# Loads and scan sums put in another order in a two-layer recurrent kernel

## What was changed

It moves the loads of the small constants from ScalarE's queue to SyncE's, behind the first four x tiles and ahead of W1; moves two x tiles of block 1 behind W1, and their statistics into slot 2 of block 0; makes four low masks of W1 on ScalarE ahead of the first block in place of eight. In a slot of stage B VectorE does the log decay sums before the gate product. In C the 16 loads of gate and up (first half) are issued one per chunk normalised; in D each load of the second half, of the down weights and of the output weights waits for a count of finished tiles. The waits on the residual's stores at the head of C go, for VectorE and ScalarE. Every chunk of the scan has five gate-and-up tiles beside it in place of five and six in turn, and 29 are left behind the scan in place of 13.

```diff
--- before.py
+++ after.py
@@ -323,7 +323,7 @@
         return [8 * b + k for k in h if 0 <= b < NB]
 
 
-    def act_load(e):
+    def sp_const(e):
         for o, i in ((bcol[:, 0:8], b_inT), (bcol[:, 8:16], b_aT), (par[:, 0:8], a_parT),
                      (b1s[:], b1c), (gam[:], gam_c), (bet[:], bet_c),
                      (dsk[:], bass.AP(Dsk.tensor, 0, [[0, 128], [1, 8]])), (bz[:], binz),
@@ -398,12 +398,12 @@
 
     def sp_a(e):
         sp_a_load(e, 0, range(4))
+        sp_const(e)
         for j in range(16):
             fg, dc = j // 4, 2 * (j % 4)
-            if j == 10:
-                sp_a_load(e, 1, (2, 3))
             e.dma_start(out=wbp[j][:], in_=W1T[dc * 128:(dc + 2) * 128, fg * 1024:(fg + 1) * 1024].rearrange(
                 "(q i) f -> i q f", q=2)).then_inc(d_wb[j], 16)
+        sp_a_load(e, 1, (2, 3))
         sp_a_load(e, 1, (0, 1))
         for b in range(NB):
             for u in range(16):
@@ -593,8 +593,6 @@
         for j in range(16):
             if 1 <= j <= 8:
                 dve_a_gates(e, 0, j - 1)
-            if j == 13:
-                dve_a_stats(e, 1, (2, 3), 0)
             e.tensor_reduce(acc[:, 2 * j:2 * j + 1], wbig[2 * j], axis=AX.X, op=ALU.add,
                             apply_absolute_value=True)._wait_ge(d_wb[j], 16).then_inc(dve_abs, 1)
         e.wait_ge(dve_abs, 16)
@@ -611,6 +609,7 @@
                     for k in w1_late(u):
                         dve_a_w1(e, k)
                     if u == 2:
+                        dve_a_stats(e, 1, (2, 3), 0)
                         dve_a_stats(e, 1, (0, 1), 2)
                     if u == 3:
                         dve_a_apply(e, 1)
@@ -680,13 +679,13 @@
             e.activation(jnk[j % 2][:], wbig[k], AF.Abs,
                          accum_out=acc[:, k:k + 1], saturate=False)._wait_ge(d_wb[j], 16).then_inc(act_abs, 1)
         e.wait_ge(dve_thr, 2)
-        for k in (k for k in LOW if k < 16):
+        for k in (k for k in LOW if k < 8):
             act_a_lt(e, k)
         for b in range(NB):
             for u in range(16):
                 Q = 8 * (b - 8) + u // 2
                 if b == 0:
-                    for k in (k for k in LOW if k // 4 == 4 + u):
+                    for k in (k for k in LOW if k // 4 == 2 + u):
                         act_a_lt(e, k)
                 if u % 2 == 0 and Q >= -9:
                     act_b_rec(e, Q)
@@ -841,14 +840,10 @@
         pe_b_trans(e, 63)
 
     def dve_b_rec(e, Q):
-        for n in heads_3(Q):
-            b, k = n // 8, n % 8
-            S = sv[b % 2][:, k, :]
-            e.wait_ge(d_sv[k // 4], 16 * (b + 1))
-            e.tensor_mul(S, S, gv[k])._wait_ge(act_r2, 8 * (n // 4) + 5 + n % 4).then_inc(dve_r3, 1)
-            e.tensor_scalar_add(S, S, 1e-7)._wait_ge(dve_r3, 3 * n + 1).then_inc(dve_r3, 1)
-            init = 0.0 if b == 0 else sv[(b - 1) % 2][:, k, 511:512]
-            e.tensor_tensor_scan(S, rd[k][:], S, init, op0=ALU.mult, op1=ALU.add)._wait_ge(dve_r3, 3 * n + 2).then_inc(dve_r3, 1)
+        dve_b_1(e, Q)
+        dve_b_32(e, Q)
+
+    def dve_b_1(e, Q):
         for n in heads_1(Q):
             b, k = n // 8, n % 8
             i = e.tensor_copy(cl[:, 0:2], car[:, k, :])
@@ -860,6 +855,16 @@
                                  op1=ALU.min)._wait_ge(dve_r1, 4 * n + 1).then_inc(dve_r1, 1)
             e.tensor_sub(rd[k][:], cl[:, 1:513], cl[:, 0:512])._wait_ge(dve_r1, 4 * n + 2).then_inc(dve_r1, 1)
             e.tensor_copy(car[:, k, :], cl[:, 512:514]).then_inc(dve_r1, 1)
+
+    def dve_b_32(e, Q):
+        for n in heads_3(Q):
+            b, k = n // 8, n % 8
+            S = sv[b % 2][:, k, :]
+            e.wait_ge(d_sv[k // 4], 16 * (b + 1))
+            e.tensor_mul(S, S, gv[k])._wait_ge(act_r2, 8 * (n // 4) + 5 + n % 4).then_inc(dve_r3, 1)
+            e.tensor_scalar_add(S, S, 1e-7)._wait_ge(dve_r3, 3 * n + 1).then_inc(dve_r3, 1)
+            init = 0.0 if b == 0 else sv[(b - 1) % 2][:, k, 511:512]
+            e.tensor_tensor_scan(S, rd[k][:], S, init, op0=ALU.mult, op1=ALU.add)._wait_ge(dve_r3, 3 * n + 2).then_inc(dve_r3, 1)
         for n in heads_2(Q):
             G = gv[n % 8]
             e.tensor_scalar_min(G, G, 1.0 - 1e-5)._wait_ge(act_r1, 8 * (n // 4) + n % 4 + 1).then_inc(dve_r2, 1)
@@ -871,9 +876,11 @@
 
     def dve_b(e):
         for Q in range(66):
+            if Q < 64:
+                dve_b_1(e, Q)
             dve_b_gs(e, Q - 2)
             if Q < 64:
-                dve_b_rec(e, Q)
+                dve_b_32(e, Q)
             if Q in (60, 61, 62, 63):
                 dve_c_xt(e, Q - 60)
             if Q in (58, 59, 60, 61):
@@ -1012,11 +1019,12 @@
 
     def pool_c_prog(e):
         e.wait_ge(pe_svt, 64)
-        for i in range(8):
-            e.dma_start(out=wg1[i][:], in_=wgT[i * 128:(i + 1) * 128, 0:1536]).then_inc(d_gu, 16)
-            e.dma_start(out=wu1[i][:], in_=wuT[i * 128:(i + 1) * 128, 0:1536]).then_inc(d_gu, 16)
         for n in range(4, NC):
             pool_c_r(e, n)
+            i = n - 6
+            if 0 <= i < 16:
+                w, W = ((wg1, wgT), (wu1, wuT))[i % 2]
+                e.dma_start(out=w[i // 2][:], in_=W[i // 2 * 128:(i // 2 + 1) * 128, 0:1536]).then_inc(d_gu, 16)
 
     def pe_c_trans(e, n):
         e.wait_ge(dve_c, 10 * n + 10)
@@ -1158,8 +1166,6 @@
             if b:
                 e.wait_ge(d_dt, 16 * b)
             else:
-                for j in range(3):
-                    e.wait_ge(d_xo[j], 16 * ((64 - j + 2) // 3))
                 e.wait_ge(pe_svt, 64)
                 e.memset(zer[:], 0.0).then_inc(dve_zer, 1)
             e.tensor_copy(dts[:], psum[small_q[b] % 5][0:8, :])._wait_ge(pe_dt, b + 1).then_inc(dve_dt, 1)
@@ -1190,6 +1196,8 @@
             e.wait_ge(pe_xs, 16 * (b - 1))
         if n == 0:
             e.wait_ge(dve_r3, 3 * 64)
+        if n == 4:
+            e.wait_ge(pool_x, 64)
         e.wait_ge(pe_ub, n + 1)
         for k in range(8):
             i = e.activation(uT[b % 2][:, k, tt * 128:(tt + 1) * 128], psb[0][:, k * 128:(k + 1) * 128], AF.Identity,
@@ -1238,7 +1244,7 @@
 
     def first_ft(c):
 
-        return 3 + 5 * c + (c + 1) // 2
+        return 3 + 5 * c
 
     def sp_d_load(e, c):
         if c < NC:
@@ -1296,17 +1302,20 @@
         sp_d_fts(e, first_ft(NC), 192)
 
     def pool_d(e):
+
         e.wait_ge(pe_xs, 128)
         e.wait_ge(d_gu, 16 * 16)
-        for i in range(8):
-            e.dma_start(out=wg2[i][:], in_=wgT[i * 128:(i + 1) * 128, 1536:3072]).then_inc(d_gu, 16)
-            e.dma_start(out=wu2[i][:], in_=wuT[i * 128:(i + 1) * 128, 1536:3072]).then_inc(d_gu, 16)
-        e.wait_ge(pe_u, 12 * NB)
+        for i in range(16):
+            w, W = ((wg2, wgT), (wu2, wuT))[i % 2]
+            e.wait_ge(pe_u, 4 * i + 1)
+            e.dma_start(out=w[i // 2][:], in_=W[i // 2 * 128:(i // 2 + 1) * 128, 1536:3072]).then_inc(d_gu, 16)
         for i in range(24):
+            e.wait_ge(pe_u, 12 * NB + 3 * i)
             e.dma_start(out=wd[i][:], in_=wdT[i * 128:(i + 1) * 128, :]).then_inc(d_wd, 16)
         e.wait_ge(pe_st, 64)
         e.wait_ge(dve_stb, 32)
         for i in range(16):
+            e.wait_ge(pe_u, first_ft(NC) + i // 2)
             e.dma_start(out=wo[i][:], in_=Wo[i * 128:(i + 1) * 128, :]).then_inc(d_wo, 16)
 
     def pe_d_prep(e, c):
@@ -1646,7 +1655,6 @@
 
         @block.scalar
         def _(e):
-            act_load(e)
             act_const(e)
             act_a(e)
             act_b(e)
```

## The program it belongs to

```python
xn = _layernorm(x)                                   # x: (8, 4096, 1024) float32
gate_x, gate_a = sigmoid(block_diag(xn, w_in)), sigmoid(block_diag(xn, w_a))
a = min(exp(-gate_a * (softplus(a_param) + 0.001)), 1 - 1e-5)
p = max(prefix_product(a), 1e-7)                     # exclusive, along the tokens
s = p * cumsum((xn * gate_x * sqrt(max(1 - a*a, 1e-5)) + 1e-7) / p)
g = silu(gelu(xn @ ternary(W1).T + b1) @ ternary(W2).T + b2)   # ternary: scale is mean |W|
x = x + s * g
xn = _layernorm(x)                                   # layer 1
z, xs, B, C, dt = split(layernorm(xn) @ W_in + b_in) # 2048, 2048, 64, 64, 8 columns
# per head: h = exp(dt*A)*h + (dt*xs) B;  y = h C + D*xs, over the tokens
s = xn + (y * silu(z)) @ W_out + b_out
g = silu((silu(xn @ wg.T) * (xn @ wu.T)) @ wd.T)     # wg, wu: (3072, 1024) integers / 127
x = x + s * g
```

## Baseline

| | us |
|---|---|
| median of 3 runs | 3038.45 |
| lowest, highest | 3035.83, 3512.85 |
| the profiled execution's own time | 3027.07 |
| its span, slowest core | 3025.5 |
| spans of the 8 cores | 2997.0 to 3025.5 |
| TensorE (PE) busy | 2858.6 (94%) |
| VectorE (DVE) busy | 1613.4 (53%) |
| ScalarE (ACT) busy | 1087.9 (36%) |
| GpSimd (POOL) busy | 306.6 (10%) |

### Profiler output for the unedited kernel

How to read it: one execution, slowest core, us unless ns; L and a number is a source line. 1 busy time by engine, 2 the same in 40 slices (tenths; PEclk the granted TensorE clock), 3 DMA queues, 4 the chain that set the end, 5 groups by cost and what they waited for, 6 DMA issues and landing times.

```text
span 3025.5 us, 39874 instructions; the slowest of 8 cores (2997.0 to 3025.5 us)
## 1 busy us (share of the span) xinstructions
PE 2858.6 (94%) x14222; PEld 1337.9 (44%) x14222; DVE 1613.4 (53%) x2806; ACT 1087.9 (36%) x1719; POOL 306.6 (10%) x437
## 2 busy tenths in 40 slices
PE   2499999999989998999999999999999989999999
PEld 1144444444434443444444444444444434444444
DVE  4854476478777752444443565665666523333333
ACT  3555555763345433334344233333333210000000
POOL 1001111013233333000110100001000100000000
PEclk9999999999999999999999999999999999999999
DMA  8478887566667658333334754457644463433432
GB/s 246 130 228 262 268 271 241 180 214 210 207 197 216 216 168 190 108 125 107 114 112 138 169 170 152 140 160 182 186 148 157 119 177 126 142 140 125 155 127 84
DMA packets 250129, 515.06 MB, mean 170 GB/s; under 512 B 21585, under 2 KB 145233, under 8 KB 242642
## 3 DMA queue, kind: packets, MB, share of 16 engines
q1 hardware_dynamic: 212994, 408.88, 41.2%
q0 software_dynamic: 35360, 103.58, 13.5%
q10 hardware_dynamic: 1584, 0.05, 0.0%
HBM read 359.88 MB, written 184.81 MB: 180 GB/s over the span
## 4 chain that ended last, share of the span: by engine, by line
PE 73%; DMA 14%; issue 4%; POOL 3%; ACT 3%; DVE 3%; SPq 0%; POOLq 0%; DVEq 0%; ACTq 0%
PE ps L519 14%; PE ps L1573 11%; PE ps L1369 11%; PE ps L1374 10%; DMA x<-xr 9%; PE ps L1584 7%; PE ps L1080 7%; PE ps L1054 6%; POOL xr L768 2%; DMA gw<-w_a 1%; PE ps L834 1%; PE ps L1331 1%; DMA hg<-hgs 1%; PE ps L1335 1%; DMA wbp<-W1T 1%
## 5 line engine op out<-in xcount | busy, mean ns | idle before, releaser
L519 PE MATMUL ps<-xnT,W1t 128*128 128x512 bf16 x2048 | 463.5, 382 | 21.4 <-ACT hst L705 11.1
L834 PE MATMUL ps<-W2t,h1s 128*128 128x512 fp8e4 x2048 | 457.4, 382 | 0.0
L1573 PE MATMUL ps<-wd,hl 128*128 128x512 bf16 x1536 | 342.0, 379 | 0.0
L519 PEld LDWEIGHTS ps<-xnT,W1t 128*128 128x128 fp8e4 x2048 | 201.2, 98 | 256.2 <-issue 31.9
L834 PEld LDWEIGHTS ps<-W2t,h1s 128*128 128x128 bf16 x2048 | 201.2, 98 | 231.4 <-issue 6.6
L1457 DVE TENSOR_TENSOR hgs<-sg,ps 128x512 bf16<-128x512 bf16 x192 | 131.8, 687 | 310.7 <-PE ps L1374 194.0
L1515 ACT ACTIVATE sg<-ps 128x512 bf16<-128x512 f32 x192 | 111.7, 597 | 443.8 <-PE ps L1369 432.4
L705 ACT ACTIVATE hst<-ps,b1s 128x512 bf16<-128x512 f32 x256 | 173.4, 689 | 191.7 <-PE ps L519 190.3
L1054 PE MATMUL ps<-uT,win 128*128 128x512 bf16 x1024 | 231.6, 385 | 6.5 <-ACT zst L1227 6.5
L1584 PE MATMUL ps<-wo,yl 128*128 128x512 bf16 x1024 | 231.5, 379 | 0.0
L1573 PEld LDWEIGHTS ps<-wd,hl 128*128 128x128 bf16 x1536 | 150.3, 98 | 181.2
(11 more groups left out here) (197 smaller groups left out, 3420.8 us busy)
## 6 DMA issues: line engine op xcount, KB each, us to landing
h<-hst SPq DMA_DIRECT2D x128, 256.0 KB, 4.0
wst<-W2T POOLq DMA_DIRECT2D x64, 512.0 KB, 7.0
h1s<-h SPq DMA_DIRECT2D x32, 1024.0 KB, 7.0
gt<-thx SPq DMA_DIRECT2D x56, 512.0 KB, 4.2
hg<-hgs SPq DMA_DIRECT2D x48, 512.0 KB, 3.6
hl<-hg SPq DMA_DIRECT2D x32, 768.0 KB, 6.3
xt<-x SPq DMA_DIRECT2D x32, 512.0 KB, 6.6
wbp<-W1T SPq DMA_DIRECT2D x16, 1024.0 KB, 25.2
```

What stands on the lines that cost most here:

```text
L519: i = e.matmul(psum[fbank(n)][:], W1t[dc][:, ft * 128:(ft + 1) * 128], xnT[b % 2][:, dc, :], start=(dc == 0), stop=(dc == 7))
L834: e.matmul(psum[g % 4][:], H[:, f, :], W2t[f][:, hf * 512:(hf + 1) * 512], start=(f == 0), stop=False)
L1573: t = e.matmul(psum[4 + g % 4][:], hl[i][:, f, :], wd[f][:, sl], start=(f == 0), stop=(f == 23))
```

## Timing with the edit

Run time went down by 1.1%.

The changed kernel takes 3006.43 us (median of 4 runs), the kernel before on the same chips 3038.69 us. The ratio is 0.9889, with a 95% interval of 0.9865 to 0.9913: about 34 us less, clear of noise and within 2%. Ratios leave out the executions in which a die ran at a lower clock, one of four of either kernel here and three of four in the experiment that issues the gate and up weights at once, of which only the fastest execution and its profile are used. The profiled execution of the changed kernel took 3005.93 us, its slowest core (core 0) 3004.4 us. The profiled execution of before, 3027.07 us, is faster than that kernel's timed runs, so spans are compared here as means of the eight cores: 3011.8 us before and 2989.1 us after.

A forecast was written before the change was run, and what follows sets the result against it. TensorE was taken to bound the kernel, busy 2858.6 of 3025.5 us. Terms of 8 + 4 + 14 + 6 + 8 = 40 us off 3038 gave 2998 us, 8 times in 10 between 2976 and 3024.

The forecast's parts named there:

- Only TensorE's idle and slow time can be given back: Whole kernel: the change returns only TensorE's idle time and time at a lowered clock, and takes no TensorE work away.
- Four masks ahead in place of eight return 8 us of a GELU wait: Start of the first feed-forward block: most of TensorE's 11.1 us stall on the GELU goes, counted as 8 us.
- Two x tiles behind W1 return 4 us, by their bytes: Start of the first block: two 512 KB tiles leave the queue ahead of the last W1 pieces, about 4 us at 246 GB/s.
- Spaced gate and up loads return 14 us at the head of the projections: Start of the second layer's projections: spacing sixteen weight loads returns about 14 of 21 us of idle time and lowered clock.
- 6 us from the later weights: Between 1680 and 2400 us: the later weights return about 6 us.
- 8 us at the scan's end, from a store held up by the output weights: At 2430 to 2446 us, behind a store held up by Wo's loads: 29 tiles and paced loads return 8 us.
- Sums ahead of the gate product cost nothing: Scan of layer 1: log decay sums ahead of the gate product, counted as nothing.
- The rival put forward for a slower time: Layer 1's scan: sums delay gate product 4.3 us in half of 64 slots; at worst 3135 us. Over 2% slower: 0.02.

## Looking back

### Why the prediction was right, and which of its terms were not

The forecast was 2998 us within 2976 to 3024; the time is 3006.43 us against 3038.69, a ratio of 0.9889 (0.9865 to 0.9913). The main cause is the spacing of the sixteen gate and up loads at the head of the input projections, which shortened that stage by 15.8 us; issued at once again in the otherwise changed kernel they lengthen it by 18.7 us, to 532.8 us. With the earlier start (10.3 us) and a shorter scan stage (9.0 us) that makes 35.1 us on the mean of the cores, of which the new order on VectorE takes 12.4 us. The sum was 40 us, and the profiles show 22.7: two terms of 8 us each came to nothing and the order cost 12.4, while the start gave 6.3 us more than was counted. That the timed gain, about 34 us, comes nearer to 40 is in part luck, as some 11 us of it lie in no stage that the profiles show.

- **Only TensorE's idle and slow time can be given back: right.** The last stage, where it never idles, lasts 558.2 us before and after, and the gains that were placed are stalls that went.
- **Four masks ahead in place of eight return 8 us of a GELU wait: wrong, 0.0 us.** The step read one wait from the row of TensorE and left out that VectorE makes the masks for the whole block without a pause (11.4 to 11.6 of every 12 us). The GELU wait fell from 11.1 to 5.5 us, and the waits for the next block's gates, whose VectorE part comes behind the last mask, rose from 3.2 to 8.4 us. With eight masks ahead again the stage is the same 522.7 us long. The statistics of two x tiles, moved into the same block, put the last mask 2.8 us later and took most of the 3.0 us that VectorE had to spare.
- **Two x tiles behind W1 return 4 us, by their bytes: right place, wrong mechanism, 10.3 us with the constants.** The tiles did not cost their 1 MB but a wait in an in-order queue: SyncE stood from 31.7 to 62.9 us for the transposes that free their buffers, with six W1 pieces behind. It left the DMA engines short of work, for 10.3 us on the mean of the cores. With the constants alone put back on ScalarE's queue, where they are first used at 30.5 us, as late as before, W1's first product still starts at 90.5 us, not at 98.2.
- **Spaced gate and up loads return 14 us at the head of the projections: right, 15.8.** The idle time and the lowered clock there both went: 69.95 of 70 us busy at clock 1.00, against 56.42 at 0.91, 0.74 and 0.89. The stores of z, which free ScalarE's buffers, land in 3.1 us in place of 19.4; with the loads issued at once again they take 23.0 us.
- **6 us from the later weights: right, 5.9, though no row was given for it.** TensorE's waits for ScalarE's gate went from 8.7 to 2.8 us on the mean of the cores; that it was the spacing and not the five tiles per chunk wasn't tried.
- **8 us at the scan's end, from a store held up by the output weights: wrong, 0.2 us.** The stall behind that store was 7.3 us on the mean of the cores and is 7.1, on single cores from 1.5 to 12.5. The other 2.9 us of the scan stage's 9.0 are in no wait read here. The step blamed the output weights alone. Issued half as fast, they leave four cores stalling 7.8 to 11.4 us; with the last stage's first 4 MB of loads moved 13 tiles later instead, no core stalls and the scan stage falls from 770.9 to 763.1 us. Those loads stand right in front of the store on SyncE's queue, before the change as after it. The Trainium skill, page "DMA: Bandwidth & Descriptors", section "Queues, rings and completion order", says that each DMA engine takes descriptors of one ring in order. The traces fit this, the store landing in 27.4 us behind the loads and in 7.0 us without them, but they do not tell the place in the queue from the bytes as such.
- **Sums ahead of the gate product cost nothing: wrong, 12.4 us.** The rival put forward for a slower time had the place right, the gate product held back, but not the path, the residual's loop of load, add and store, and it took the price from the sums' own 1346 and 802 ns in 32 slots, 137 us. Part of that went into time in which VectorE waited anyway for ScalarE's SiLU, 95.5 us before and 68.3 us after, and little of the rest reached TensorE. What counted is that the sums' first operand comes by DMA: VectorE waited 36.3 us in eight slots for it, against 1.6 us in one before, and the product behind it waited too. It frees the banks into which TensorE transposes the recurrence, and TensorE's wait for the product itself went from 2.3 to 14.5 us on the mean of the cores. With the old order put back alone it is 3.0 us, and the stage of the recurrence falls from 535.3 to 526.2 us. The Trainium skill, page "PSUM — Partial Sum Buffer", section "Engine vs sequencer instructions", says that VectorE's queue is strictly first in, first out. The trace agrees: the product's delay came and went with the waits put in front of it.

### What to carry to other kernels

Prefetches that fill the DMA engines delay the small stores that free the next buffers (23.0 us in place of 3.1 here); look for a store's landing time, not for the mean DMA share, and space the loads or move them from in front of the store. On an in-order queue an instruction costs its longest wait to all behind it, so before something is put first, look at what it waits for: two tiles' buffer wait held 6 MB of weights 31 us here and the start 10 us, and a load held the gate product. A wait read on one engine is only worth its length if the engine that feeds it has slack: ask when the producer's last item is done, and the gain is bounded by that. And a stall has to be read on all cores: the one behind the store at the scan's end changed by up to 8.4 us on single cores and by 0.2 us on their mean.

### What the hardware showed that was not expected

Eleven loads of constants of 0.5 to 16 KB took SyncE 10.7 us to issue (2.91 to 13.62 us), about 1 us each. W1's first piece therefore went out at 13.62 us; with the constants on ScalarE's queue it went out at 3.39 us, and yet W1's first product started no earlier (90.5 us against 87.9). The scan stage of one kernel differed by 15 us between cores (763.1 to 778.2 us), mostly by one stall behind a store, 5.4 to 12.5 us on five cores and 1.5 to 2.8 us on three.
